# Two layers of cross-attention on eight cores: every engine's order, the PSUM banks and the engines of copies laid out anew, and broadcast columns turned with a zero step

## The diff under test

The order of the steps is new on all four computing engines; in TensorE's list the three waits on final_added are gone, and W1 and M are waited for in other places. The banks are new, and the scores have a table of their own (S_BANK), apart from the queries (T_BANK). These steps change engine: from ScalarE to VectorE copy_M, high_W(1), norm_ctx(2) and (3), copy_xT(3), copy_yvT(3), copy_t(3), high_ctx(0), high_o(3), copy_ctx1(2), and the making of C(1); from GpSimd to VectorE norm_probs(0) and (1) and bias_o(3); from VectorE to ScalarE scale_A(1), copy_t(2), norm_fside(3), copy_probT(0) and (1), copy_x1T(1) and (3), copy_ctx1(0). The four copies of GpSimd that repeated a column 128 times are gone: TensorE reads the column with a step of zero. Some semaphores are merged or split by group, with the same meaning.

```diff
@@ -42,26 +42,27 @@
 BO, LNG_ROW, LNB_ROW, BV1_ROW, NROW = 0, 2, 3, 4, 5
 
 
-B1_BANK, M_BANK, W1_BANK, C1_BANK, WR_BANK, MEAN_BANK, BIAS_BANK = 1, 2, 3, 3, 2, 0, 7
-K_BANK = (0, 3)
-A_BANK = (2, 6)
-AT_BANK = (5, 0)
-V_BANK = (7, 5)
-W_BANK = (5, 6)
-XT_BANK = (4, 7, 0, 7)
-YVT_BANK = (6, 6, 0, 6)
-T_BANK = (3, 4, 2, 1)
-PT_BANK = (7, 4, 5, 1)
-CT_BANK = (0, 7, 6, 0)
-PROJ_BANK = (4, 5, 4, 5)
-OT_BANK = (7, 2, 0, 2)
-FC_BANK = ((1, 6), (4, 7), (5, 3), (1, 6))
-X1T_BANK = (0, 2, 0, 1)
-T1_BANK = (4, 7, 6, 0)
-S1_BANK = ((2, 5), (3, 4), (2, 1), (4, 6))
-P1T_BANK = (7, 3, 5, 0)
-C1T_BANK = (5, 0, 7, 4)
-PROJ1_BANK = ((7, 3), (2, 1), (6, 3), (5, 2))
+B1_BANK, M_BANK, W1_BANK, C1_BANK, WR_BANK, MEAN_BANK, BIAS_BANK = 1, 4, 2, 7, 4, 6, 3
+K_BANK = (0, 4)
+A_BANK = (2, 7)
+AT_BANK = (5, 2)
+V_BANK = (3, 3)
+W_BANK = (4, 7)
+XT_BANK = (3, 6, 6, 2)
+YVT_BANK = (7, 0, 7, 7)
+T_BANK = (0, 5, 1, 1)
+S_BANK = (2, 6, 5, 0)
+PT_BANK = (0, 2, 5, 0)
+CT_BANK = (3, 1, 3, 6)
+PROJ_BANK = (6, 4, 7, 0)
+OT_BANK = (2, 1, 3, 5)
+X1T_BANK = (2, 2, 2, 0)
+T1_BANK = (4, 4, 3, 4)
+P1T_BANK = (2, 1, 2, 7)
+C1T_BANK = (7, 3, 4, 0)
+FC_BANK = ((5, 4), (6, 1), (7, 3), (1, 4))
+S1_BANK = ((0, 6), (5, 7), (6, 5), (0, 1))
...
             constants()
-            repeat_b1()
             root_x(0)
             root_x(1)
             root_yv(0)
             shift_yv(0)
             root_x(2)
-            repeat_key_bias()
             root_yv(1)
             shift_yv(1)
             root_yv(2)
+            shift_yv(2)
             root_x(3)
-            shift_yv(2)
             root_yv(3)
             shift_yv(3)
-            norm_probs(0)
+            scale_fc()
             sum_bo()
             mul_mean()
-            scale_fc()
-            norm_probs(1)
-            norm_probs(2)
+            mul_bf()
             mul_b0()
             low_W(0)
+            norm_probs(2)
             norm_probs(3)
-            repeat_mean()
-            mul_bf()
             low_F()
-            repeat_biases()
             root_out(0)
-            root_out(1)
             bias_o(0)
             bias_o(1)
+            root_out(1)
+            root_out(2)
             bias_o(2)
-            bias_o(3)
-            root_out(2)
             root_out(3)
 
...
             warm_exp()
-            make_C(1)
             copy_keys(0)
             copy_A(0)
             copy_keys(1)
+            scale_A(0)
             copy_xT(0)
             copy_A(1)
             copy_xT(1)
-            scale_A(0)
-            copy_M()
+            scale_A(1)
             norm_fside(0)
             norm_ctx(0)
+            copy_t(0)
+            copy_values(0)
             copy_yvT(0)
-            copy_values(0)
+            copy_xT(2)
             norm_fside(1)
-            copy_xT(2)
             norm_ctx(1)
-            copy_t(0)
+            exps(0)
+            copy_yvT(1)
             copy_t(1)
-            copy_yvT(1)
-            norm_ctx(2)
-            copy_xT(3)
-            exps(0)
-            norm_ctx(3)
             copy_yvT(2)
-            copy_t(3)
+            copy_t(2)
+            norm_fside(3)
+            copy_values(1)
             exps(1)
-            copy_yvT(3)
+            copy_probT(0)
+            average_F()
+            high_W(0)
+            acc_bf()
+            copy_probT(1)
+            acc_b0()
             exps(2)
-            high_W(0)
-            copy_values(1)
-            high_ctx(0)
             exps(3)
-            high_W(1)
-            average_F()
-            copy_probT(2)
             high_ctx(1)
-            acc_b0()
-            acc_bf()
-            high_ctx(2)
+            copy_W1()
+            copy_biases()
             high_F()
             copy_probT(3)
             high_o(0)
+            high_ctx(2)
+            high_o(1)
             high_ctx(3)
-            high_o(1)
-            copy_W1()
-            copy_biases()
+            copy_x1T(0)
             high_o(2)
-            high_o(3)
-            copy_x1T(0)
             copy_t1(0)
+            copy_x1T(1)
             copy_t1(1)
+            exps1(0, 0)
             copy_x1T(2)
-            exps1(0, 0)
             exps1(0, 1)
             exps1(1, 0)
             exps1(1, 1)
+            copy_x1T(3)
             copy_prob1T(0)
             copy_prob1T(1)
             exps1(2, 0)
             exps1(2, 1)
+            copy_ctx1(0)
             copy_ctx1(1)
+            copy_prob1T(2)
             exps1(3, 0)
             exps1(3, 1)
-            copy_prob1T(2)
             copy_prob1T(3)
-            copy_ctx1(2)
             copy_ctx1(3)
...
@@ -674,13 +631,13 @@
             def turn_columns(dst, src, n, ready):
 
                 for k in range(n):
-                    last = pe.transpose(dst[:, 128 * k:128 * k + 128], src[:, k, :], ident[:])
+                    last = pe.transpose(dst[:, 128 * k:128 * k + 128], src[:, k:k + 1].broadcast_to([128, 128]), ident[:])
                 last.then_inc(ready, 1)
 
             def turn_b1():
                 pe.wait_ge(idents_made, 2)
-                pe.wait_ge(b1_repeated, 1)
-                turn_columns(bank[B1_BANK], b1_rep, 2 * CQ, b1_turned)
+                pe.wait_ge(Wk_loaded[0], 16)
+                turn_columns(bank[B1_BANK], col[:, B1:B1 + 2 * CQ], 2 * CQ, b1_turned)
 
             def keys(a):
...
             def turn_key_bias():
                 pe.wait_ge(idents_made, 2)
-                pe.wait_ge(wr_repeated, 1)
-                turn_columns(bank[WR_BANK], wr_rep, CQ, wr_turned)
+                pe.wait_ge(M_copied, 1)
+                turn_columns(bank[WR_BANK], Mf[:, :, DK], CQ, wr_turned)
 
             def turn_mean():
                 pe.wait_ge(idents_made, 2)
-                pe.wait_ge(mean_repeated, 1)
-                turn_columns(bank[MEAN_BANK], mean_rep, CQ, F_averaged)
+                pe.wait_ge(mean_found, 1)
+                turn_columns(bank[MEAN_BANK], mean_col, CQ, F_averaged)
 
             def turn_biases():
                 pe.wait_ge(idents_made, 2)
-                pe.wait_ge(bias_repeated, 1)
-                turn_columns(bank[BIAS_BANK], bias_rep, CQ, bias_turned)
+                pe.wait_ge(bias_summed, 2)
+                turn_columns(bank[BIAS_BANK], bias_col[:, 2 * CQ:3 * CQ], CQ, bias_turned)
 
             def turn_rows(dst, src, ready):
...
             def scores(g):
 
                 pe.wait_ge(tT_copied[g], 1)
-                pe.wait_ge(yvT_copied, g + 1)
+                pe.wait_ge(yvT_copied[g], 1)
                 for j in range(4):
                     at = slice(128 * j, 128 * j + 128)
-                    last = pe.matmul(bank[T_BANK[g]][:, at], tT[g][:, at], yvT[g][:, at], start=True, stop=True)
+                    last = pe.matmul(bank[S_BANK[g]][:, at], tT[g][:, at], yvT[g][:, at], start=True, stop=True)
                 last.then_inc(s_ready, 1)
...
-            warm_clock(9, bank[7][:, 0:128])
+            warm_clock(8, bank[7][:, 0:128])
             keys(0)
             turn_b1()
-            warm_clock(2, bank[7][:, 0:128])
+            warm_clock(3, bank[7][:, 0:128])
             multiply_A(0)
+            turn_x(0)
             keys(1)
-            turn_x(0)
             turn_A(0)
+            turn_x(1)
             multiply_A(1)
-            turn_x(1)
+            queries(0, 0)
             turn_A(1)
             multiply_M()
-            queries(0, 0)
+            queries(1, 0)
             queries(0, 1)
-            queries(1, 0)
+            values(0)
             turn_yv(0)
-            values(0)
+            turn_x(2)
             queries(1, 1)
-            turn_x(2)
-            multiply_W(0)
+            scores(0)
             queries(2, 0)
             queries(2, 1)
             turn_yv(1)
-            scores(0)
+            values(1)
+            pe.wait_ge(M_copied, 1)
+            multiply_W(0)
+            turn_yv(2)
+            scores(1)
             turn_x(3)
-            scores(1)
-            turn_yv(2)
+            turn_probs(0)
+            scores(2)
+            turn_yv(3)
             queries(3, 0)
             queries(3, 1)
-            turn_yv(3)
-            scores(2)
-            turn_probs(0)
-            pe.wait_ge(W_biased, 1)
-            values(1)
-            multiply_W1()
-            scores(3)
             context(0)
             turn_probs(1)
+            turn_key_bias()
+            turn_mean()
             multiply_W(1)
+            scores(3)
             context(1)
-            turn_key_bias()
+            multiply_W1()
+            turn_biases()
+            project(0)
             turn_probs(2)
-            project(0)
-            turn_mean()
+            layer1_offsets()
+            project(1)
             turn_probs(3)
+            pe.wait_ge(W1_ready, 1)
+            turn_o(0)
+            pe.wait_ge(bias_ready, 1)
             context(2)
-            project(1)
-            turn_o(0)
+            turn_o(1)
             context(3)
-            turn_o(1)
-            project(2)
             fc(0, 0)
             fc(0, 1)
```

(253 more changed lines are left out.)

105 lines of the change are left out of this document (37 added, 68 removed).

## The computation

```python
def layer0(text, audio, video):          # text 64x128x256, audio and video 64x128x128
    out = cma(text, audio, a) + cma(text, video, v) + text
    return ln(out) @ fc_W + fc_b + out
def cma(x1, x2):                         # E = 256
    q, k, v = ln(x1) @ Wq + bq, ln(x2) @ Wk + bk, ln(x2) @ Wv + bv
    return softmax(q @ k.T * E ** -0.5) @ v @ Wo + bo
def layer1(query, key):                  # query = layer0(...), key = audio
    Q, K, V = query @ Wq + bq, key @ Wk + bk, key @ Wv + bv
    return query + softmax(Q @ K.T * 256 ** -0.5) @ V @ Wo + bo
```

## The kernel as it stood

| | before |
|---|---|
| median of 3 runs | 71.38 us (71.18 to 71.42) |
| profiled execution: its time, its span on the slowest core | 71.81 us, 70.0 us |
| busy: TensorE products, weight loads | 62.8 us (90%), 57.1 us (82%) |
| busy: VectorE, ScalarE, GpSimd | 49.4 us (71%), 40.2 us (57%), 31.0 us (44%) |
| chain that ended last, by engine | PE 71%; DMA 12%; ACT 6%; DVE 4%; issue 2% |
| largest piece of the chain that is not PE | the load of `second`, 12% |

### Profiler output for the unedited kernel

The page is one execution under the profiler, slowest core; times in us unless marked ns, Lnnn a source line. Parts: engine busy times, 40 slices in busy tenths (PEclk is TensorE's granted clock), DMA queues, the critical chain, the costliest instruction groups (busy, mean ns, idle before and its releaser), DMA issues.

```text
span 70.0 us, 1405 instructions; the slowest of 8 cores (68.7 to 70.0 us)
## 1 busy us (share of the span) xinstructions
PE 62.8 (90%) x434; PEld 57.1 (82%) x434; DVE 49.4 (71%) x184; ACT 40.2 (57%) x128; POOL 31.0 (44%) x51
## 2 busy tenths in 40 slices
PE   4998359999999996999999999999999999999920
PEld 4997237798978994999899999999989897978900
DVE  0080489199999849645719999989989995887450
ACT  0733026684997999997999964026030585486200
POOL 5143040818568509978894270459986000000000
PEclk9999999999999999999999999999999999999999
DMA  0889899999999830000000000000000000002635
GB/s 2 253 154 188 291 294 313 321 287 305 229 348 258 315 129 7 5 0 0 0 9 0 0 0 0 0 0 5 0 0 9 0 5 0 0 0 83 217 125 175
DMA packets 3991, 7.57 MB, mean 108 GB/s; under 512 B 400, under 2 KB 1680, under 8 KB 3984
## 3 DMA queue, kind: packets, MB, share of 16 engines
q1 hardware_dynamic: 3552, 6.70, 31.3%
q10 hardware_dynamic: 432, 0.79, 5.0%
HBM read 6.44 MB, written 1.05 MB: 107 GB/s over the span
## 4 chain that ended last, share of the span: by engine, by line
PE 71%; DMA 12%; ACT 6%; DVE 4%; issue 2%; SPq 1%; DVEq 0%
PE bank L665 23%; DMA second<-in_all 12%; PE bank L658 6%; PE bank L808 6%; PE bank L660 5%; PE bank L659 5%; PE bank L764 4%; PE bank L865 3%; PE bank L848 3%; PE bank L859 3%; PE bank L836 3%; PE bank L795 3%; PE bank L801 2%; DVE X L1207 2%; PE bank L778 2%; ACT prob L542 2%
## 5 line engine op out<-in xcount | busy, mean ns | idle before, releaser
L665 PE MATMUL bank<-xT,A 128*128 128x256 f32 x32 | 7.7, 383 | 0.0
L665 PEld LDWEIGHTS bank<-xT,A 128*128 128x128 f32 x32 | 5.8, 190 | 0.9 <-issue 0.3
L310 POOL TENSOR_TENSOR rstd<-wide_var,nhalf 128x4 f32<-128x4 f32 x4 | 4.2, 1056 | 4.0 <-DVE wide_var L1086 3.9
L542 ACT ACTIVATE prob<-bank,nmax 128x128 f32<-128x128 f32 x16 | 5.7, 377 | 0.1
L672 PE MATMUL bank<-zeros 128*128 128x128 f32 x22 | 4.8, 402 | 1.0 <-POOL zeros L282 1.0
L325 POOL TENSOR_TENSOR prob<-prob,ri 128x512 f32<-128x512 f32 x4 | 4.2, 1044 | 3.2 <-DVE ri L1142 3.2
L306 POOL TENSOR_TENSOR rstd<-wide_var,nhalf 128x2 f32<-128x2 f32 x4 | 2.9, 729 | 5.8 <-DVE wide_var L1070 5.8
L377 POOL TENSOR_TENSOR X<-O,bias_row 128x512 f32<-128x512 f32 x4 | 5.0, 1286 | 0.7 <-ACT bias_row L419 0.7
L672 PEld LDWEIGHTS bank<-zeros 128*128 128x128 f32 x22 | 4.4, 305 | 1.0 <-POOL zeros L282 1.0
L419 ACT ACTIVATE xT<-bank 128x512 f32<-128x512 f32 x6 | 3.6, 598 | 2.7 <-PE bank L836 2.7
L1060 DVE BATCH_NORM_STATS2 st<-X 128x6 f32<-128x256 f32 x8 | 3.0, 415 | 2.9 <-DMA X<-in_all 2.9
(11 more groups left out here) (149 smaller groups left out, 192.9 us busy)
## 6 DMA issues: line engine op xcount, KB each, us to landing
YV<-in_all SPq DMA_DIRECT2D x4, 256.0 KB, 9.9
X<-in_all SPq DMA_DIRECT2D x3, 256.0 KB, 9.3
value_w<-in_all SPq DMA_DIRECT2D x2, 384.0 KB, 10.0
out<-X SPq DMA_DIRECT2D x3, 256.0 KB, 2.1
row<-in_all SPq DMA_DIRECT2D x1, 640.0 KB, 14.1
WqT<-in_all ACTq DMA_DIRECT2D x2, 257.0 KB, 7.8
turned<-in_all SPq DMA_DIRECT2D x1, 512.0 KB, 14.7
Y1T<-in_all SPq DMA_DIRECT2D x1, 512.0 KB, 16.6
```

What stands on the lines that cost most here:

```text
L310: pool.tensor_tensor(rstd[g][:, PER:STATS], wide_var[g][:, PER:STATS], nhalf[:], ALU.pow).then_inc(yv_rooted, 1)
L542: last = act.activation(prob[g][:, j, :], bank[T_BANK[g]][:, 128 * j:128 * j + 128], ACT.Exp, bias=nmax[g][:, j:j + 1], scale=1.0, accum_o ...
L665: last = pe.matmul(dst, lhsT, rhs, start=(k == 0), stop=(k == len(terms) - 1))
```

## Forecast, written ahead of the run

TensorE was taken to set the time from about 10 to 66 us. Start 0.44, yvn wait 0.5 and tail 0.2 sum to about 1.1 us, so 71.38 becomes 70.3 us, range 69.0 to 72.0 us.

## On the chip

Change in run time: -1.2%.

The kernel after takes 70.45 us (median of 13 runs) against 71.42 us before, measured side by side: ratio 0.9883, 95% interval 0.9849 to 0.9917, so 0.97 us less by the medians of the times and 0.84 us by the ratio, which leaves out the few runs that were slow as a whole. The profiled execution took 70.43 us; its slowest core spans 68.3 us, and the cores' medians fell from 69.1 and 69.2 us on the two dies to 68.1 and 67.8 us.

A forecast was written before the change was run, and what follows sets the result against it.

The forecast's parts named there:

- What bounds the kernel: From about 10 to 66 us TensorE's matmul passes set the time; only its idle time, the start and the tail can be won.
- the start: TensorE waits 0.8 us for the second key weights; turn_x(0), now ahead of keys(1), fills 0.44 us of it.
- the tail: Last copies and products: one of two 0.38 us ScalarE copies is hidden, 0.4 us, less 0.2 us for new small waits.
- Main cause, first half: Mid-kernel, TensorE's 0.5 us wait for yvn, written by VectorE behind other work, was counted as gone.
- Zero-step columns: The copies that GpSimd no longer makes were claimed to be off the path; no gain was counted for them.
- The way to end slower: scores(0) waits on three ScalarE evictions; stalls of 0.5 us or more at three or four places give 72.5 us; slower 0.24.

## Review

### Why the prediction was right, and which steps of it were not

The prediction was 70.3 us and the measured time is 70.45 us; the direction holds. The gain comes from two gaps of TensorE that were closed: a wait for one operation of VectorE that ran beside one of GpSimd (0.48 us), and a wait for ScalarE's copies near the end (0.34 to 0.39 us). That the sum came so close is partly luck, as its terms do not all hold and their errors cancel.

- **What bounds the kernel.** It was said that TensorE's passes stand back to back from about 10 to 66 us, and that only its idle time, the start and the tail can be won. This held: the same 434 products are run, the last group of them starts 1.16 us sooner (63.93 to 62.77 us, medians of eight cores), and what follows it is the same 1.78 us of VectorE and the stores.
- **Main cause, first half: an operation of VectorE stretched by one of GpSimd.** It was said that TensorE's wait of 0.5 us for yvn, a normalised context that VectorE writes, would vanish and be gained in full. Its size was right: with nothing but norm_fside(3), the step that writes it, moved ahead of one other step of VectorE in the kernel before, the kernel took 0.9932 of its time (0.9907 to 0.9957), 0.48 us less. Its reason was wrong. The prediction put the wait down to VectorE's other work ahead. In fact one operation of 128x128 took 1.07 us, where the others took 0.34 us, because GpSimd's product prob of 1.05 us ran beside it. With every list unchanged and only GpSimd's product made to wait until VectorE had written yvn, the kernel took 0.9928 of its time (0.9904 to 0.9952): the same gain. The Trainium skill, SBUF — State Buffer, section "Who interferes with whom", says of the port pair that these two engines share, for a VectorE instruction in a mode with two ports, which it says an operation like this one (tensor_scalar) can enter: "Whoever issues first gets the shared pair for the whole instruction; the other **fully blocks** (not throttle)". The trace agrees for VectorE's second operation: it began just after the product's start at 26.23 us and ended at 27.37 us, 0.09 us after the product's end at 27.28 us. It does not show the other direction: VectorE's first operation was running from 26.07 to 26.39 us, and the product still took its 1.05 us. In which mode VectorE ran no run here shows.
- **Main cause, second half: the tail.** It was said that one of two copies of ScalarE is hidden, worth 0.4 us, less 0.2 us for new waits. The mechanism held and the deduction was too large. With the tail put back into the kernel after, the ratio to the kernel before was 0.9931 (0.9903 to 0.9959) in place of 0.9883 (0.9849 to 0.9917), or 0.9876 (0.9847 to 0.9905) for the kernel after with its start put back, timed beside it: 0.34 to 0.39 us, a rough size, as the intervals overlap. Its trace shows 1.19 us for eight passes of 0.88 us, as TensorE waits there for the copy of the probabilities just made; in the kernel after the last such group is followed at once. But the tail is not worth this alone: with a similar early tail and the moved norm_fside(3) in the kernel before, the time was 1.0069 of it, because the exponentials of the second layer came too late for it (59.35 us for group 2 and 62.22 us for group 3, against 58.19 and 60.57 us in the kernel after) and TensorE waited 0.40 and 0.28 us for those of group 2. Those of group 3 also stood behind a copy of ScalarE that waited 0.72 us for context1(1), which the kernel after makes earlier. So the tail's gain leans on other parts of the new order, which the prediction did not count; the place of context1(1) and the interleaving of the second layer are the likeliest, and neither was tried alone.
- **The start: the step that failed.** It was said that turning x ahead of the second keys fills a wait of 0.8 us and wins 0.44 us. With the start put back into the kernel after, it took 0.9876 of the time of the kernel before (0.9847 to 0.9905), as good as with it. The traces show two things that were overlooked, though neither was tried alone. The row came from the slowest core, where a load was late; five of the other seven showed no wait there, and two waited 0.40 and 0.63 us. And TensorE's list now asks earlier for what VectorE makes: it waits 0.4 to 0.5 us for xn on six of the eight cores, and on two another 0.75 and 0.56 us for C.
- **Zero-step columns.** It was said that GpSimd's copies were off the path. Without them, and nothing else changed, the ratio was 1.0 (0.9973 to 1.0027).
- **The way to end slower.** A stall of scores(0) behind ScalarE's evictions was feared. It did not come: the tT copy of ScalarE stood ahead of turn_yv(0) in time, at 16.39 us, and scores(0) started at 18.37 us, 0.93 us after the four passes before it, which take 0.87 us.

The parts come from ratios, and so the whole must: 0.0117 of 71.42 us, 0.84 us (the medians differ by 0.97 us). The two parts shown, 0.48 and 0.34 to 0.39 us, make 0.82 to 0.87 us, so nothing is left over that the runs could show. It fits that the new order with the tail put back, 0.9931, is worth no more than the one move of norm_fside(3) in the kernel before, 0.9932. In the forecast sum of 1.14 us the start was 0.44 us too much and the tail 0.14 to 0.19 us too little.

### What to carry to other kernels

When an engine waits for a short operation of VectorE, read that operation's minimum, median and maximum before its place in the list: if one instance is three times as long, look for an operation of GpSimd over it, and keep the two apart, by a move or even by a wait. Read a wait on all cores before counting it: the one of 0.77 us on the slowest core was missing on five others, and filling it won nothing here. An order that asks for results earlier needs the engines that make them reordered too: the move of norm_fside(3) and a similar early tail, put by themselves into the old order, made the kernel slower (1.0069).

### What the runs showed of the hardware

Operations of VectorE and GpSimd that lie side by side are longer in the kernel after too: of its two products prob on VectorE, the one beside GpSimd's long weighted products took 1389 ns, and the other 693 ns; of those three of GpSimd, the last took 1725 ns and the others at most 1274 ns. Not every overlap costs time. In the kernel before two operations on yvn ran from 22.60 to 23.19 us beside GpSimd's rstd, which has only 128x4 elements and took 1.11 us, and they kept their usual length, 0.59 us for both.

The tile's line of the kernel after (duration ns min/median/max):

```profile
L1110 DVE TENSOR_TENSOR prob<-prob,ri x2: 693/1041/1389, 23.6 to 28.0; 128x512 f32<-128x512 f32 x2
```

The longer one ended at 29.34 us, and turn_probs(1) waited 0.28 us for it, so it looks as if a like collision is still in the kernel; a version without it was not tried.

At the start the passes of TensorE stand 0.22 us apart, and later 0.11 us, while the granted clock of the profiled cores is listed as 1.00 in both stretches. When the closer spacing begins differs from core to core and not by kernel: the eight passes behind the first warming products took between 1.03 and 1.79 us over the cores of the kernel before (18 warming passes), and between 0.96 and 1.87 us over those of the kernel after (16). The four turned columns among them took 0.43 to 0.85 us in both, so the zero step does not slow them. The wider spacing cost nothing on the profiled cores, since TensorE waited for WqT afterwards in both.
